# Last tile's lower products first, a side-masked copy for the level-three place, rows and decisions reordered

## The edit

The level-three place leaves the upper products: they cover 2 places (128 columns) instead of 3 (192) for each of four masked copies, and three products of 64 columns, on a new copy of the samples masked only by side, make the level-three place. This takes one more mask spread, one more ScalarE copy and one more VectorE masking (half as wide) per chunk, and drops the copying of that place's weights. For the last tile, lower products go ahead of upper ones, its sums are taken in three parts, and two unsorts are moved behind its products. On VectorE, rows of the second batch are centred and scaled ahead of the last batch's output, first decisions move into the RNN's last turns, the comparison of segment ends is cut into steps between decisions, both sides of the top decisions are compared directly, and slot indices are converted behind the first slot comparison. TensorE's order in the sort and its filler products change, and GpSimd decides two batches in one pass.

```diff
-UPPER_AT = [(2 + k // 2 - k % 2 * 2, 2 + k % 2 * 2) for k in range(COPIES)]
+UPPER_AT = [(COPIES + k // 2, 2 + k % 2 * 2) for k in range(COPIES)]
...
 N_BIAS_LOADS = 2 * 14
-FC_AT, TURNED_AT, SCORED_AT = (38, 43), (42, None), (44, None)
-ROWS_GAPS = (((39, 0), (39, 1), (40, 0), (40, 1), (41, 0), (41, 1)), ((44, 0), (44, 1), (45, 1)))
+FC_AT, TURNED_AT, SCORED_AT = (38, 43), (42, None), (43, None)
+ROWS_GAPS = (((39, 0), (39, 1), (40, 0), (40, 1), (41, 0), (41, 1)), ((43, 1), (44, 0), (44, 1)))
+WAYS_GAP = (44, 1)
...
 UNSORT_LAG = 2
 AWAKE_FIRST = (18, 10, 10, 2)
-AWAKE = (12, 4, 6)
+AWAKE = (9, 4, 4, 6)
 
...
+        def choose_group(eng, s, batch, by):
 
             js = places_of(batch)
-            link(eng.tensor_tensor(way_a[:, js, :, 0], ones_h[:, 0:1].unsqueeze(2).broadcast_to([P, 2, ABOVE]),
-                                   way_a[:, js, :, 1], ALU.subtract))
             eng.tensor_tensor(group[:, js, :].rearrange("p t (a b) -> p t a b", b=2),
                               way_a[:, js, 0, :].unsqueeze(3).broadcast_to([P, 2, 2, 2]), way_a[:, js, 1:, :],
                               ALU.mult).then_inc(s[f"group_by_{by}"], 1)
...
                                      base=-CH, pattern=[[-1, COPIES], [-COPIES, SIDES], [0, CH]], channel_multiplier=1))
+            setup(pool.tensor_tensor(sel_side[:, :, :], sel[:, 0, :, :], sel[:, 1, :, :], ALU.add))
+            for k in range(2, COPIES):
+                setup(pool.tensor_tensor(sel_side[:, :, :], sel_side[:, :, :], sel[:, k, :, :], ALU.add))
...
-                choose_group(pool, link, s, batch, "pool")
-                choose_bucket(pool, link, s, batch, "pool")
+                choose_group(pool, s, batch, "pool")
+                pool.wait_ge(s["group_by_pool"], batch + 1)
+                if batch == 0:
+                    choose_bucket(pool, link, s, places_of(0), "pool")
+            ways(2)
             pool.wait_ge(s["group_by_dve"], 1)
-            choose_bucket(pool, link, s, 2, "pool")
+            choose_bucket(pool, link, s, slice(places_of(1).start, places_of(2).stop), "pool")
 
             def choose(c):
                 pool.wait_ge(s["path_ways_ready"], c + 1)
...
                 if low_next:
                     dve.wait_ge(s_w2h, n + 1)
-                    if n < PIECES - 1:
-                        low_part(at, PIECE).then_inc(s_w2p, 1)
-                    else:
-                        link(low_part(at, PIECE))
-                        both = w2_p[:, :, :, :].rearrange("p a (g n) c -> p a g n c", n=G_POSITIONS)
-                        for part in range(2):
-                            last = v.tensor_copy(both[:, part, :, 1:COPIES, :], both[:, part, :, 0:1, :].broadcast_to(
-                                [P, GROUPS, COPIES - 1, CH]))
-                        last.then_inc(s_w2p, 1)
+                    low_part(at, PIECE).then_inc(s_w2p, 1)
...
                 last.then_inc(s["xt_ready"], 1)
+
+            def ways_above(s, batch):
+
+                dve.wait_ge(s["scores_done"], batch + 1)
+                scores = p_above[batch].rearrange("p (t n) -> p t n", n=ABOVE)
+                for side, op in enumerate((ALU.is_le, ALU.is_gt)):
+                    last = v.tensor_scalar(way_a[:, places_of(batch), :, side], scores, 0.0, None, op)
...
                     if stage == 2:
-                        return row_variances(s, batch)
+                        row_variances(s, batch)
+                        if (turn, l) == WAYS_GAP:
+                            token_ways(s, 0)
+                        return
                     if stage == 3:
...
                     dve.wait_ge(s["xs_high_ready"], c + 1)
-                n = 2 * c + q
+                n, here = MASKS * c + q, slice(c * CSLOTS, (c + 1) * CSLOTS)
                 dve.wait_ge(s["keep_ready"], n + 1)
+                if q == MASKS - 1:
+                    v.tensor_tensor(x_side[:, :, here], xs[:, :, here],
+                                    keep[:, n % KEEPS, 0, :].unsqueeze(1).broadcast_to([P, 2, CSLOTS]),
+                                    ALU.mult).then_inc(s["x_masked"], 1)
+                    return
                 v.tensor_tensor(x_mask[c][:, 2 * q:2 * q + 2, :, :],
-                                xs[:, :, c * CSLOTS:(c + 1) * CSLOTS].unsqueeze(1).broadcast_to([P, 2, 2, CSLOTS]),
+                                xs[:, :, here].unsqueeze(1).broadcast_to([P, 2, 2, CSLOTS]),
                                 keep[:, n % KEEPS, :, :].unsqueeze(2).broadcast_to([P, 2, 2, CSLOTS]),
                                 ALU.mult).then_inc(s["x_masked"], 1)
...
 
+            def last_sums(s, run, nth):
+
+                i = SLOT_TILES - 1
+                parts = ((0, 0, UNMASKED), (512, UNMASKED + 1, A_PLACES), (M1 * CH, UNMASKED + A_PLACES + 2, UNMASKED))
+                for step, (at, to, n) in enumerate(parts):
+                    if step == 0:
+                        dve.wait_ge(s["top_done"], 1)
+                    else:
+                        dve.wait_ge(s["y_done"], 2 * i + step)
+                    first = (0, A_PLACES, M1)[step]
+                    v.tensor_tensor(ended[:, to:to + n, :], p_y[i % 2][:, at:at + n * CH].rearrange("p (s c) -> p s c", c=CH),
+                                    coef[:, i, first:first + n].unsqueeze(2).broadcast_to([P, n, CH]),
+                                    ALU.mult).then_inc(s["weighed_ready"] if step else s["ended_part"], 1)
+                    if step == 0:
+                        dve.wait_ge(s["ended_part"], 1)
+                        v.tensor_reduce(ended[:, UNMASKED, :], ended[:, 0:UNMASKED, :].rearrange("p s c -> p c s"), AX.X,
+                                        ALU.add).then_inc(s["ended_part"], 1)
+                    if step == 1:
+                        dve.wait_ge(s["weighed_ready"], 2 * i + 1)
+                        dve.wait_ge(s["ended_part"], 2)
+                        v.tensor_reduce(ended[:, to + n, :], ended[:, to - 1:to + n, :].rearrange("p s c -> p c s"), AX.X,
+                                        ALU.add).then_inc(s["ended_part"], 1)
+                dve.wait_ge(s["weighed_ready"], 2 * i + 2)
+                dve.wait_ge(s["ended_part"], 3)
+                link(v.tensor_reduce(total[:, 0, :], ended[:, UNMASKED + A_PLACES + 1:, :].rearrange("p s c -> p c s"), AX.X,
+                                     ALU.add))
+                link(v.tensor_copy(ys[:, i, 0, :], total[:, 0, :]))
+                v.tensor_tensor(ys[:, i, 1, :], total[:, 0, :], ys[:, i, 0, :],
+                                ALU.subtract).then_inc(s["ys_by_dve"], 1)
+                dve.wait_ge(s["ys_by_dve"], nth + 1)
+
             def outputs(s, run):
 
                 if run:
...
             s = ends[0]
-            token_ways(s, 0)
+            centred_rows(1)
+            high_rows(s, 1)
             samples_and_output(s, 2)
             row_statistics(2)
             row_variances(s, 2)
-            centred_rows(1)
+            low_rows(s, 1)
             centred_rows(2)
-            for batch in (1, 2):
-                high_rows(s, batch)
-                low_rows(s, batch)
-            agreement()
+            high_rows(s, 2)
+            low_rows(s, 2)
             dve.wait_ge(s_pool, N_POOL_SETUP)
             token_ways(s, 1)
-            token_ways(s, 2)
-            dve.wait_ge(s["ways_ready"], 3)
-            choose_group(v, link, s, 2, "dve")
+            for step in range(3):
+                agreement(step)
+            link(ways_above(s, 2))
+            choose_group(v, s, 2, "dve")
+            ways_under(s, 2)
+            agreement(3)
             dve.wait_ge(s["group_by_pool"], 2)
             dve.wait_ge(s["group_by_dve"], 1)
             slots_of_tokens(s)
...
                     bring(s, 0, j)
-                    slot_tile_groups(s, j)
-                if run == 0:
-                    dve.wait_ge(s_count, 1)
-                    v.tensor_scalar(more[0:1, 0:1], p_agree, P * 2 * KH * (SEG - 1) - 0.5, float(SEG),
-                                    ALU.is_lt, ALU.mult).then_inc(s_more, 1)
+                    if j == 0:
+                        v.tensor_copy(slot_h[:, :], slot[:, :]).then_inc(s["slots_ready"], 1)
                 for j in range(TILES):
                     bring(s, 1, j)
+                    slot_tile_groups(s, j)
+                    if run == 0 and j == HALF - 1:
+                        dve.wait_ge(s_count, 1)
+                        v.tensor_scalar(more[0:1, 0:1], p_agree, P * 2 * KH * (SEG - 1) - 0.5, float(SEG),
+                                        ALU.is_lt, ALU.mult).then_inc(s_more, 1)
                 sorted_rows(s, 0)
                 for j in range(TILES):
                     bring(s, 2, j)
                     if j == HALF - 1:
                         mask_x(s, 0, 0)
                 mask_x(s, 0, 1)
+                mask_x(s, 0, 2)
                 groups_of_tiles()
                 sorted_rows(s, 1)
...
```

(131 more changed lines are left out.)

14 lines of the change are left out of this document (8 added, 6 removed).

## The computation

```python
# x: (8, 750, 64) -> h: (8, 735, 64)
w_eff = cos(phases) * w_real - sin(phases) * w_imag
h = conv1d(x, w_eff)                      # 16 taps, VALID
h = h + fc(rnn(rnn(layernorm(h))))        # two tanh RNN layers of width 256, 735 steps
# tree of depth 7 over layernorm(h), 255 nodes, one path of 8 nodes for each token
current = 0
for _ in range(8):
    score = dot(x_t, w1s[current]) + b1s[current]
    nodes.append(current); logits.append(score)
    current = current * 2 + (score > 0) + 1
out = sum(gelu(abs(logits[i])) * (x_t @ w2s[nodes[i]] + b2s[nodes[i]]) for i in range(8))
h = h + out
```

## Baseline

| what | value |
|---|---|
| time, median of 3 runs (range) | 132.06 us (131.19 to 132.87) |
| profiled execution: its time | 130.83 us |
| profiled execution: span of the slowest core (all cores) | 129.1 us (126.4 to 129.1) |
| TensorE matmul busy | 113.2 us, 88% |
| VectorE busy | 96.6 us, 75% |
| GpSimd busy | 60.3 us, 47% |
| ScalarE busy | 51.6 us, 40% |
| from 100 to 112 us of the span: PE / DVE / POOL busy | 12.0 / 9.5 / 8.2 us |
| granted clock of TensorE, 75 to 80 us, and 80 to 120 us | 0.67, 1.00 |

### One profiled run, no edit

The page is one execution under the profiler, slowest core; times in us unless marked ns, Lnnn a source line. Parts: engine busy times, 40 slices in busy tenths (PEclk is TensorE's granted clock), DMA queues, the critical chain, the costliest instruction groups (busy, mean ns, idle before and its releaser), DMA issues.

```text
span 129.1 us, 5369 instructions; the slowest of 8 cores (126.4 to 129.1 us)
## 1 busy us (share of the span) xinstructions
PE 113.2 (88%) x2144; PEld 85.7 (66%) x2144; DVE 96.6 (75%) x304; ACT 51.6 (40%) x213; POOL 60.3 (47%) x183
## 2 busy tenths in 40 slices
PE   5999957897896999999979699999999999999830
PEld 2336825785895999998864345586668767877520
DVE  1569366995979988887868979894899299927650
ACT  0761725897474888877740203510310221010000
POOL 7346038998997000001105782003588468647810
PEclk9999999999779999999999958999999999999995
DMA  3876489295077343000000000000000000000002
GB/s 32 158 217 220 77 145 226 52 218 113 5 169 160 105 114 83 10 6 15 10 12 4 0 5 0 0 0 5 0 0 5 0 0 5 0 5 5 0 5 69
DMA packets 9447, 7.28 MB, mean 56 GB/s; under 512 B 4650, under 2 KB 8010, under 8 KB 9418
## 3 DMA queue, kind: packets, MB, share of 16 engines
q1 hardware_dynamic: 8332, 6.86, 23.3%
q10 hardware_dynamic: 1086, 0.04, 0.5%
HBM read 6.59 MB, written 0.20 MB: 53 GB/s over the span
## 4 chain that ended last, share of the span: by engine, by line
PE 48%; DVE 18%; DMA 13%; POOL 6%; ACT 5%; issue 4%; SPq 2%; DVEq 0%; POOLq 0%
PE pairs L1326 47%; DMA early<-weights_dram 7%; DMA w_f<-w_dram 5%; DVE h_lo L800 3%; POOL rs L601 2%; DVE w_f L1012 1%; DVE w_p L832 1%; ACT h_hi L1230 1%; DVE weighed L1026 1%; ACT w_hi L1209 1%; DVE xt L904 1%; DVE xp L785 1%; SPq L454 1%; POOL summed L699 1%; DVE xb L999 1%
## 5 line engine op out<-in xcount | busy, mean ns | idle before, releaser
L1326 PE MATMUL pairs<-h_hi,w_hi 128*128 128x49 f16 x492 | 34.2, 186 | 0.9 <-ACT h_hi L1230 0.6
L1326 PEld LDWEIGHTS pairs<-h_hi,w_hi 128*128 128x128 f16 x492 | 25.2, 97 | 2.3 <-ACT h_hi L1230 1.1
L1230 ACT ACTIVATE h_hi<-pairs 128x98 f16<-128x98 f32 x82 | 21.0, 257 | 13.3 <-PE pairs L1326 12.9
L1326 PE MATMUL pairs<-h_hi,w_lo 128*128 128x49 f16 x324 | 25.8, 186 | 0.2 <-issue 0.2
L1326 PE MATMUL pairs<-h_lo,w_hi 128*128 128x49 f16 x324 | 22.9, 187 | 2.8 <-DVE h_lo L800 2.4
L1326 PE MATMUL pairs<-ident_h 128*128 128x512 f16 (+1 forms) x64 | 18.2, 442 | 1.9 <-POOL ident_h L561 1.6
L1326 PEld LDWEIGHTS pairs<-h_lo,w_hi 128*128 128x128 f16 x324 | 17.2, 98 | 3.8 <-DVE h_lo L800 3.3
L1326 PE MATMUL pairs<-w_p,w_f 128*128 x144 | 18.9, 286 | 0.0
L1326 PEld LDWEIGHTS pairs<-h_hi,w_lo 128*128 128x128 f16 x324 | 18.6, 97 | 0.3 <-issue 0.3
L800 DVE TENSOR_TENSOR h_lo<-h_f,h_hi 128x98 f16<-128x98 f32 x52 | 15.1, 291 | 4.5 <-ACT h_f L1232 2.8
L1026 DVE TENSOR_TENSOR weighed<-pairs,coef 128x384 f32<-128x384 f32 x18 | 9.5, 550 | 8.7 <-POOL coef L442 6.7
(11 more groups left out here) (213 smaller groups left out, 238.9 us busy)
## 6 DMA issues: line engine op xcount, KB each, us to landing
w_f<-w_dram SPq DMA_DIRECT2D x4, 512.0 KB, 6.8
w_f<-w_dram SPq DMA_DIRECT2D x4, 256.0 KB, 4.8
early<-taps_dram SPq DMA_DIRECT2D x2, 256.0 KB, 5.7
early<-weights_dram SPq DMA_DIRECT2D x1, 512.0 KB, 9.6
w_f<-w_dram SPq DMA_DIRECT2D x4, 128.0 KB, 2.7
early<-weights_dram SPq DMA_DIRECT2D x1, 384.0 KB, 8.8
w2t_f<-w_top_dram SPq DMA_DIRECT2D x2, 192.0 KB, 4.5
w_f<-w_dram SPq DMA_DIRECT2D x6, 64.0 KB, 2.5
```

What stands on the lines that cost most here:

```text
L1230: a.activation(h_hi[l][:, :, to:to + SEG], z, ACT.Tanh, scale=1 / WSCALE).then_inc(hi_ready, 1)
L1326: return mm(z, w, x, start=start, stop=True, skip_group_check=True)
```

## A guess before measuring

The prediction took the last batch's rows and decisions to bound the part before the sort, and VectorE's coefficients and GpSimd's sums the end; -1.0 + 1.5 - 0.2 and some tenths off made about zero, 131.6 us, range 129.8 to 133.0 us.

## Measured

New time over old: 1.0163, so slower.

The changed kernel took 132.89 us (median of 4 runs, 132.48 to 134.34), the kernel before 132.24 us on the same chip (131.19 to 132.87). The ratio of after to before is 1.0163, 95% interval 1.0114 to 1.0212: slower by 1.5 to 2.8 us. Each ratio in this document is to the kernel before on the same chip and leaves out executions that fell into a slower state of some cores at a lower granted clock, and of the profiles shown only that of the kernel that masks by side twice is of a slower one (137.32 us).

The account below looks back on a forecast made before the run.

Parts of the forecast that it names:

- VectorE and not TensorE sets the pace of the tiles: Tiles: coefficients come 12.4 us apart, about 9.2 us VectorE work plus 3.2 us from path scores to coefficients.
- 0.5 us per masking: Tile chunks on VectorE: one more half-width masking, about 0.5 us, three times, delaying coefficients.
- TensorE's saving becomes waiting: Tiles: TensorE's 1.7 us saving turns largely into a wait for a free product buffer.
- rows and decisions come 1.0 us earlier: Before the sort: earlier second-batch centring and scaling and a dropped subtraction start the sort about 1.0 us earlier.
- the last tile gains 0.2 us: End of kernel: only the wait between the last two unsorts goes, some 0.2 us.
- The small gain from dropped weight copies: Weight copies that the change drops: some tenths of a us off the total.
- -1.0 + 1.5 - 0.2: Whole kernel: sort start 1.0 us earlier, three maskings adding 1.5 us, unsort wait 0.2 us shorter.
- the slower case that the forecast had named: VectorE: each new masking takes nearly 1 us, last coefficients 2 us later, 134.0 us; chance 0.06 for slower by over 2%.

## Looking back

### Why the prediction was wrong

**The outcome.** The forecast was 131.6 us, a hair faster; the change made the kernel slower by 1.6% (1.1 to 2.1%). The main cause is the side-masked copy, whose masking on VectorE lies in the loop that limits the tree. Put into the old kernel by itself, with its cheaper products, it gave a ratio of 1.0163 (1.0084 to 1.0242); taken out of the changed kernel, it left 0.9966 (0.9905 to 1.0026). In the profile the three maskings lengthen their stretches by 0.37, 0.47 and 0.43 us, 1.27 us together; with each masking done twice the coefficients moved another 0.5 us apart, from 12.83 to 13.3 us.

**That VectorE and not TensorE sets the pace of the tiles: right.** The forecast read a loop out of the timeline, 9.2 us of VectorE's work and 3.2 us from path scores to coefficients, and charged it 0.5 us per masking, 1.5 us in all. It was 1.27 us. VectorE does wait 2.3 us in each chunk, which looks like slack, but it waits for coefficients that its own earlier work released late. By the Trainium skill, page "VectorE: DVE Perf Modes", section "Side-by-side: where the cycles go for N=2048 bf16", an operation on 16-bit data in the 2x mode handles two elements a cycle beside about 158 cycles of fixed cost. An estimate from that page for the new masking is (384 + 158) / 0.96 = 565 ns, and the trace has 550 to 584 ns.

**That TensorE's saving becomes waiting: right.** With the level-three columns left out and nothing in their place, about 0.32 us of products less for each of nine tiles, the ratio was 1.0015 (0.9976 to 1.0054), and TensorE's waits for GpSimd's sums grew from 1.4 to 4.2 us. TensorE was the busiest engine by far, 88% against 75% for VectorE. The Trainium skill, page "Perfetto Trace Analysis", section "Identifying the Most-Contended Engine", wants TensorE judged by the share of its peak rate that it reaches and by the busy share of its weight loads rather than by matmul time. Here the weight loads are 66%, under VectorE's 75%, and this case agrees in the order of the two.

**That rows and decisions come 1.0 us earlier: wrong, and this is the step that failed.** From the last batch's output to the sorted rows the kernel after took 11.21 us instead of 11.50, a gain of 0.29 us. The forecast followed VectorE alone. VectorE's rows were ready 0.6 us earlier, counted from that output (2.98 instead of 3.60 us), but TensorE, which takes its queue in order, first waited 0.48 us for the second batch's copy on ScalarE, did its scores and then four filler products of 1.02 us in all. With the fillers taken out the group came 4.65 instead of 5.20 us after the output, the sorted rows came after 10.65 us, 0.85 us earlier than before, and the ratio to the kernel before was 1.0041 (0.9982 to 1.0100). So most of the forecast 1.0 us was there to be had, and 0.55 us of it was lost behind the filler. Between group and slots one small VectorE operation grew from 0.18 to 0.34 us, now beside GpSimd's decision on two batches.

**That the last tile gains 0.2 us: wrong, and on three cores the end was longer.** In the median of the cores the way from the last coefficients to the output stayed at 8.9 us. The forecast took GpSimd's sums of tiles six and seven for what sets the end. In the kernel before, VectorE's sum of tile eight came last, 8.2 us after the coefficients, against 7.6 us for GpSimd's. In the kernel after it was GpSimd's, at 7.8 us against 7.2, and it was the same with the last tile put back into the old order (8.80 us to the output), so the new order gained nothing. Without the side copy it gained 0.12 us (8.77 us on all eight cores). What the forecast also missed is that TensorE's wait ahead of the last two unsorts grew from 1.16 to 2.4 or 2.5 us. On three of eight cores, the three with the longest spans, these unsorts then ran at a granted clock of 0.50 to 0.53, 1.42 to 1.46 us instead of 0.87, and the output came 0.5 us later than before. With the level-three columns alone left out of the old kernel, three cores lost as much there, while the ratio was 1.0015; so the profiles show the loss, and what it is worth in the measured time isn't shown.

**The small gain from dropped weight copies isn't visible.** The last batch's output came 0.60 us later in the profiled execution. This stays open: the three additions on GpSimd that the side selection takes, tried alone, gave a ratio of 1.0009 (0.9959 to 1.0059), and that point lay 0.7 us apart in the profiles of four kernels that are the same up to there.

**The sum.** The forecast's terms, -1.0 + 1.5 - 0.2, make +0.3 us, "some tenths" for the weight copies bring them to about zero, and zero is 132.1 us; the 131.6 us that it gave lies 0.5 us under its own sum, for no stated reason. With the measured 0.29 us in place of 1.0 us and nothing for the last tile, the same sum would have been 1.5 - 0.3 = +1.2 us: the right side, and 0.3 us short of the lower end of the measured 1.5 to 2.8 us. With 1.27 us for the maskings, -0.29 us for the rows and the 0.5 us that the three slowest cores lost at the end it is 1.5 us, and what lies above that isn't placed.

### What to carry to other kernels

Before trading work from TensorE to VectorE, find the loop that repeats: add up one period of the engine that feeds it, with the latency that comes back to it, and compare that with the period in the profile (9.2 + 3.2 = 12.4 us here). An engine that waits a little in each period can still be the one without slack. Where the metric is the slowest core, look at that core's own end and not only at the median. A gain on one engine arrives only if the next engine's in-order queue is free at that moment, so look for filler work standing ahead of the consumer.

### What the runs showed of the hardware

After a wait of about 2.5 us on TensorE, late in the kernel, the clock was down on some cores and not on others. In the kernel after, the wait behind the last products was 2.48 us on core 4 and 2.49 us on core 0. Busy time by windows, core 4, then core 0 (PE, PEld, DVE, ACT, POOL busy, granted clock, DMA share, GB/s):

```profile
124.50:126.10 1.60, 1.42 (x24) 1.27 (x24) 0.00 (x0) 0.00 (x0) 0.03 (x1) 0.55 0.00 0
```

```profile
123.60:125.00 1.40, 0.86 (x24) 0.76 (x24) 0.00 (x0) 0.00 (x0) 0.40 (x2) 1.00 0.00 0
```

The same 24 products took 1.42 us at a granted clock of 0.55, close to the lower level of 1.2 GHz, and 0.86 us at the full 2.4 GHz, 0.56 us more at the very end. The same can be read in all nine profiled executions. Where the wait ahead of these products was 1.15 to 1.19 us (the kernel before, that kernel with the three GpSimd additions, and the changed kernel without the side copy), the granted clock was 1.00 on all 24 cores. Where it was 2.4 to 2.7 us (the six kernels with fewer columns), it was 0.50 to 0.74 on 22 of 48 cores, and the products took 1.07 to 1.46 us there.

The Trainium skill, page "TensorE: Matmul & The Clock Gate", section "What's actually happening", says that the throttled state is the default and activity releases it; the trace agrees, as it is the longer wait that the lower clock follows. So work taken off TensorE ahead of such a wait can lengthen the end on some cores: with nothing but the level-three columns left out, three cores took 9.35 to 9.46 us from the last coefficients to the output, where the kernel before took 8.89. With the last tile in its old order, and the same wait of 2.42 us, the products took 0.87 us on one core and 1.43 us on another.

The second thing is how much VectorE's operations stretch beside GpSimd. The masking of 128x1536 elements took 1.07 us at one point of a chunk and 1.76 us at another, while GpSimd's addition of 128x192 that ran with it took 1.19 us instead of 0.59:

```profile
105.17 1.76 DVE L1033 TENSOR_TENSOR early<-xs,keep 128x1536 f16<-128x1536 f16 x1
```

```profile
106.19 1.19 POOL L707 TENSOR_TENSOR summed<-summed 128x192 f32<-128x192 f32 x1
...
111.00 0.59 POOL L707 TENSOR_TENSOR summed<-summed 128x192 f32<-128x192 f32 x1
```

The kernel before has the same 1.76 and 1.07 us at these two points. The new masking, half as wide, took 0.55 to 0.58 us and was hardly stretched, so the slower case that the forecast had named, nearly 1 us for each, didn't come.
